# A decoder layer on eight cores: four query/key slots with POOL's work in quarters, x loaded once with the bias by a product, a mask tile of five blocks

## The chip, the cores and the metric

One Trainium2 chip. The kernel runs on all 8 cores, each with one sequence of the batch (512 tokens of 256 features); no core talks to another. The metric is device time in microseconds (us) of the slowest core.

## The reference

Float32 throughout. Per sequence `x` (512x256) and context `ctx` (512x256):

```python
x = x + attention(layernorm(x))       # 16 heads of 16; see below
x = x + mlstm(layernorm(x), ctx, ctx) # 4 heads of 64: gates from [q, k, v], decay matrix D by
                                      # cumulative log forget gates, C = q k^T / 8 * D, normalised,
                                      # h = C v, then a norm for each head
x = x + experts(layernorm(x))         # 8 experts 256 -> 1024 -> 256, relu, weighted by a sigmoid
                                      # gate where it is over 0.5; all tokens go through all experts
```

The attention mixes two parts. With q, k, v = x Wqkv + b, random features q' = exp(q P - |q|^2/2 - max) + 1e-4 and k' likewise (24 per head), and the window mask `keep = (j <= i) & (j >= i - 128)`:

```python
l_scores = q k^T * SCALE + mask                  # local softmax within the window
global_qk = relu(q' k'^T * SCALE + mask)         # features within the window, subtracted
global_out = q' cumsum(k' v)                     # features over all the past
g_log_norm = log(q' cumsum(k') - sum(global_qk)) + q_stab + k_stab
log_norm = logaddexp(logsumexp(l_scores), g_log_norm)
out = (softmax(l_scores - log_norm) - global_qk * g) v + global_out * g   # g = exp(stabs - log_norm)
return out @ out_w.T + out_b
```

## The kernel before, in words

**Tiles and stages.** The 512 tokens are four chunks of 128 (`NT`). TensorE works into eight PSUM banks (A0 to E), and a list written out by hand (`prologue_groups`, `attention_groups`, `late_groups`) says which group of products uses which bank in which order; `begin` waits for the bank's last reader, `end` tells that the bank is full. Each engine has its own program, in an order also written by hand, and they meet by semaphores.

*Prologue.* x is loaded in four chunks into `xh`; VectorE takes mean and variance (`stats`, L1011 and L1014), POOL the reciprocal root (`rsqrt`, L630 and L631), VectorE normalizes (L1018). TensorE turns each chunk (`turn_x1`, L1469), ScalarE copies it (L783), TensorE projects it (`project`, L1480), VectorE adds the bias `bqkv_bc` (`add_bias`, L1042), TensorE turns queries and keys (`turn_qk`, L1488), ScalarE rounds them to a high part (`qk_high`, L791) and VectorE takes the low part (`qk_low`, L1054). Both parts lie in `qkhl`, which has two slots: chunk t uses slot t % 2, so `qk_high(2)` and `qk_high(3)` wait until the store of chunk t - 2 to `qk_dram` has landed. POOL squares queries and keys (`squares`, L682) and VectorE sums them (L1058). `random_features` (L1498) gives the exponents of the features, `key_logits` (L1075, L1078) and `query_logits` finish them. SP loads the stored parts back as stacks of rows (L527) for the dot products of three terms, and likewise the features (stores L535, loads L546).

*Attention.* For each chunk c eight steps of two heads: scores of the next chunk (`scores`, L1531 the mask by a product with the identity, L1536 the dots), feature scores of this one (`feature_scores`, L1547), maxima and exponentials, POOL's sum (L748), transposes (L1557), products with v (L1568), and `sum_features` (L1522) for the next chunk.

*Between.* The last chunk's projection and residual (`residual`, L1177), the gates of the mLSTM (`gates`: L1193, L1194, the scans L1196 and L1201), its products, `head_out` (L1236 to L1244), `normalize_head` (L1259, L1263) and the third layernorm. Beside it the first experts' weights are split in a high part (ScalarE, L892) and a low part: six pieces of 128x1024 by POOL (`weights_low`, L715), the others by VectorE (L1304).

*Experts.* 64 steps of an up product (L1756), two relu passes on ScalarE (L991, L993), a low part on VectorE (L1430) and a down product (L1776); `accumulate` (L1342) adds an expert's result to x1. At the end four stores on SP's queue (L608).

**Fillers.** `FILLERS` lists products without a use (L1456 with `ident`, L1458 with the mask) that TensorE runs ahead of a group, 16 ahead of the first transposes (`x1T` 0) and 20 ahead of the first feature product (`sg` 0 0), among others.

**Constants.** POOL makes masks and constants by memset and select (`make`, `select`), SP loads 12 small arrays (L557 to L562), ScalarE's queue loads the weights `wqkv` in two parts (L768, L772) and, between them, `proj` eight times into `pd` (L771). POOL's `finish_constants` waits for the 12 loads and stands between `squares(1)` and `squares(2)`. x is loaded a second time, whole, into `x_in` (L563), to which POOL adds the output bias (L740).

## Time and profile before

| what | us |
|---|---|
| runs | 395.38, 399.01, 430.48 (median 399.01) |
| profiled execution, its own time | 394.49 |
| its span, slowest core (4) | 392.7 |
| spans of the eight cores | 391.2 to 392.7 |
| busy: TensorE, VectorE, ScalarE, POOL | 353.4, 231.4, 201.1, 96.1 |

The span runs from the first to the last instruction of a core; the profiled execution's own time is 1.8 us longer. TensorE is busy for 90% of the span, fillers counted. Rows of a timeline are: start, duration, engine, line, operation, output and inputs, and in brackets the idle time before it and what ended it. In PE's rows x8 stands for eight instructions that follow one another.

### The profile page before, as it was taken

Reading aid. Unit: us, or ns where it says so; the run is one execution under the profiler, and the core shown is the slowest. Engines: PE = TensorE matmul, PEld = TensorE weight load, DVE = VectorE, ACT = ScalarE, POOL = GpSimd, SP = SyncE. Lnnn points to the kernel's source line nnn. Section 1 sums busy time; section 2 is a strip of 40 time slices with the busy share of each in tenths; the row PEclk is TensorE's granted clock in tenths of the full one; section 3 lists DMA queues with packets and bytes.
Section 4 is the critical chain, followed back from the end, with each engine's and each line's share of the span. In section 5 each row is a group of like instructions: output and inputs, shape, how many; then the busy total and the mean of one; then the engine's idle time right before and its main releaser. Section 6 shows DMA issues by size and latency. Waiting matters only on the chain.

```text
span 392.7 us, 6491 instructions; the slowest of 8 cores (391.2 to 392.7 us)
## 1 busy us (share of the span) xinstructions
PE 353.4 (90%) x2381; PEld 303.6 (77%) x2381; DVE 231.4 (59%) x493; ACT 201.1 (51%) x448; POOL 96.1 (24%) x121
## 2 busy tenths in 40 slices
PE   6977779679888879886999999999999999999995
PEld 6575576567675668765999989989899898989894
DVE  4578966277587694787566544564645626464423
ACT  3314657257474444313834436765666656656441
POOL 7842722035274455452521000000000000000000
PEclk9986998959999999999999999999999999999999
DMA  7555898974496320311110001543150423300001
GB/s 170 172 142 155 182 145 190 123 150 103 118 207 127 99 90 2 108 55 53 56 53 3 2 0 55 152 117 108 54 156 6 143 72 107 108 1 2 1 2 53
DMA packets 48879, 35.77 MB, mean 91 GB/s; under 512 B 7752, under 2 KB 46416, under 8 KB 48848
## 3 DMA queue, kind: packets, MB, share of 16 engines
q1 hardware_dynamic: 48048, 34.56, 36.1%
q10 hardware_dynamic: 800, 0.80, 0.7%
q8 instruction: 19, 0.31, 0.3%
q14 instruction: 12, 0.10, 0.1%
HBM read 28.53 MB, written 6.82 MB: 90 GB/s over the span
## 4 chain that ended last, share of the span: by engine, by line
PE 64%; DVE 14%; DMA 5%; ACT 5%; issue 4%; POOL 4%; SPq 3%; POOLq 0%; ACTq 0%; DVEq 0%
PE bankA L1756 10%; PE bankB L1776 7%; PE bankC L1776 6%; PE bankC L1756 6%; PE bankB L1756 6%; PE bankE L1776 4%; PE bankD L1776 4%; PE bankC L1557 2%; DMA split<-f_dram 2%; PE bankD L1667 2%; ACT E L821 2%; PE bankE L1522 2%; DMA xh<-in_x 2%; SPq L527 1%; PE bankD L1568 1%
## 5 line engine op out<-in xcount | busy, mean ns | idle before, releaser
L1430 DVE TENSOR_TENSOR hidr<-kf,hidr 128x512 fp32r<-128x512 f32 x64 | 45.1, 704 | 86.5 <-ACT kf L993 86.3
L748 POOL TENSOR_TENSOR E<-E,GP 128x512 f32<-128x512 f32 (+1 forms) x32 | 37.3, 1171 | 59.6 <-DVE GP L1146 59.3
L1756 PE MATMUL bankA<-qkhl,split 128*128 128x512 f32 (+1 forms) x192 | 44.0, 367 | 0.0
L991 ACT ACTIVATE hidr<-bankA,b1p 128x512 fp32r<-128x512 f32 (+1 forms) x32 | 20.3, 634 | 37.4 <-PE bankA L1756 37.4
L1756 PEld LDWEIGHTS bankA<-qkhl,split 128*128 128x128 f32 x192 | 31.3, 189 | 4.9 <-issue 0.3
L1776 PEld LDWEIGHTS bankB<-split,hidr 128*128 128x128 f32 x240 | 32.0, 189 | 3.4 <-DVE hidr L1430 1.4
L1776 PE MATMUL bankB<-split,hidr 128*128 128x256 f32 x240 | 33.9, 282 | 0.7 <-DVE hidr L1430 0.7
L1776 PE MATMUL bankC<-split,hidr 128*128 128x256 f32 x240 | 33.9, 282 | 0.0
L1776 PEld LDWEIGHTS bankC<-split,hidr 128*128 128x128 f32 x240 | 31.0, 191 | 0.1
L963 ACT ACTIVATE GP<-bankC 128x512 f32<-128x512 f32 (+1 forms) x32 | 17.4, 545 | 25.7 <-PE bankC L1557 25.4
L1756 PE MATMUL bankB<-qkhl,split 128*128 128x256 f32 (+1 forms) x144 | 28.6, 340 | 1.2 <-DVE qkhl L1276 1.2
L1756 PE MATMUL bankC<-qkhl,split 128*128 128x256 f32 (+1 forms) x144 | 28.6, 341 | 0.0
L991 ACT ACTIVATE hidr<-bankC,b1p 128x256 fp32r<-128x256 f32 (+1 forms) x24 | 14.0, 583 | 26.5 <-PE bankC L1756 26.5
L1146 DVE SCALAR_TENSOR_TENSOR GP<-bankB,aa,win 128x256 f32<-128x256 f32 (+1 forms) x64 | 25.4, 442 | 2.5 <-PE bankB L1547 2.4
L821 ACT ACTIVATE E<-bankA,nmx 128x256 f32<-128x256 f32 x48 | 22.3, 473 | 6.9 <-DVE nmx L1121 6.9
L1756 PEld LDWEIGHTS bankB<-qkhl,split 128*128 128x128 f32 x144 | 21.5, 188 | 4.5 <-issue 2.1
L1756 PEld LDWEIGHTS bankC<-qkhl,split 128*128 128x128 f32 x144 | 21.6, 189 | 2.6 <-issue 0.3
L991 ACT ACTIVATE hidr<-bankB,b1p 128x256 fp32r<-128x256 f32 (+1 forms) x24 | 13.9, 579 | 16.3 <-PE bankB L1756 16.3
L1776 PEld LDWEIGHTS bankD<-split,hidr 128*128 128x128 f32 x144 | 20.1, 189 | 2.6 <-DVE hidr L1430 0.6
L1776 PE MATMUL bankE<-split,hidr 128*128 128x256 f32 x144 | 21.2, 283 | 0.0
L1776 PE MATMUL bankD<-split,hidr 128*128 128x256 f32 x144 | 21.1, 283 | 0.0
L1121 DVE TENSOR_REDUCE nmx<-bankA 128x2 f32<-128x512 f32 x24 | 16.4, 685 | 7.6 <-PE bankA L1536 7.3
(307 smaller groups left out, 736.6 us busy)
## 6 DMA issues: line engine op xcount, KB each, us to landing
wraw<-in_w SPq DMA_DIRECT2D x16, 512.0 KB, 3.7
split<-f_dram SPq DMA_DIRECT2D x48, 96.0 KB
f_dram<-split SPq DMA_DIRECT2D x16, 256.0 KB, 4.1
qk_tm<-in_w SPq DMA_DIRECT2D x8, 512.0 KB, 3.7
wqkv_sb<-in_w SPq DMA_DIRECT2D x8, 512.0 KB, 4.4
split<-qk_dram SPq DMA_DIRECT2D x48, 64.0 KB, 3.0
qk_dram<-qkhl SPq DMA_DIRECT2D x4, 512.0 KB, 4.4
xh<-in_x SPq DMA_DIRECT2D x4, 128.0 KB, 4.7
```

The source lines that it names most:

```text
L748: nc.gpsimd.tensor_tensor(e, e, GW[:, u % 2, :, 0:slots(c), :], ALU.add).then_inc(p_ready, 1)
L821: ins = nc.scalar.activation(E2[c % 2][:, h, 0:slots(c), :], src[:, 0:slots(c), :], ACT.Exp, bias=nmx[:, h:h + 1], accum_out=sume[:, h:h + 1])
L963: nc.scalar.activation(PT[:, s % 2, :, 0:a, :], src, ACT.Copy).then_inc(evac_of("pT", c, s - 2), 1)
L991: nc.scalar.activation(hidr[:, n % RING, 0, i * w:(i + 1) * w], bank("up", n)[:, i * w:(i + 1) * w], ACT.Relu, bias=b1p[:, e, k:k + 1])
L1121: nc.vector.tensor_reduce(nmx[:, 2 * u:2 * u + 2], src, AX.X, ALU.max, negate=True).then_inc(nmx_ready, 1)
L1146: ins = nc.vector.scalar_tensor_tensor(GW[:, u % 2, i, 0:slots(c), :], src[:, 0:slots(c), :], aa[:, h:h + 1], win[:, c % 2:c % 2 + slots(c ...
L1430: nc.vector.tensor_tensor(hidr[:, n % RING, 1, :], hid[:, n % RING, :], hidr[:, n % RING, 0, :].bitcast(F32), ALU.subtract).then_inc(hid_s ...
L1522: ins = nc.tensor.matmul(dst[:, :], w[:, :], kf[:, j, :, :].rearrange("p h m -> p (h m)"), start=j == 0, stop=j == c)
L1557: ins = nc.tensor.transpose(dst[:, o:o + P], E2[c % 2][:, 2 * u + i, k, :], ident[:, :])
L1667: ins = nc.tensor.matmul(dst[:, i * (XD + 1):(i + 1) * (XD + 1)], slot[:, c0:c0 + P], ctx_in[:, tc, h, :], start=tc == 0, stop=tc == sc)
L1756: ins = nc.tensor.matmul(dst[:, o:o + chunks * P], w1p[e % 2][w][:, c, k * P:(k + 1) * P], x3[s][:, c, tokens], start=m == 0, stop=m == le ...
L1776: ins = nc.tensor.matmul(dst, hidr[:, n % RING, s, o + t * P:o + (t + 1) * P], w2p[e % 2][w][:, k, :], start=k == 0 and m == 0 and t % 2 = ...
```

## The change

It has parts that touch the prologue, the low parts of the weights, and the end.

- `qkhl_late` gives chunks 2 and 3 slots of their own in the memory of `E1`, which attention uses from chunk 1 on; the wait of `qk_high` for the stores goes, and `scores_exp(1, 0)` waits for the stores of chunks 2 and 3 instead.
- `weights_low` on POOL makes four instructions of 128x256 of each one of 128x1024.
- x is loaded once, in chunks, into `x_in`; VectorE normalizes from there to `xh`, and POOL adds the bias to `x_in` in four pieces.
- The bias `bqkv` is loaded as one row (ScalarE's queue), spread over the partitions by two products with a row of ones, and copied to `bqkv_bc` by ScalarE. The weights' load waits for the first chunk of x. `proj` is loaded on SP's queue, ahead of the 12 constants.
- `ones` (now 256 wide) is made ahead of the identity and serves as `ones_row` too.
- `maskr` has five blocks of 128 columns, so that the mask product of the scores reads four that follow one another.
- Fillers: 5 instead of 16 ahead of `x1T` 0, 10 instead of 20 ahead of `sg` 0 0.
- The last `accumulate` waits for two of the four chunks first (`last_down`), and the four stores of the result are shared out between SP's and ScalarE's queues.

```diff
+BIAS_PARTS = ((0, 2 * D), (2 * D, D))
+POOL_PARTS = 4
+    g.extend([(("bias", 0), "D"), (("bias", 1), "E")])
-FILLERS = {("x1T", 0): 16, ("sg", 0, 0): 20, ("sg", 1, 0): 20,
+FILLERS = {("x1T", 0): 5, ("sg", 0, 0): 10, ("sg", 1, 0): 20,
...
-        maskr = sb("maskr", [P, 3, P], F32R)
+        maskr = sb("maskr", [P, 5, P], F32R)
-        ones = sb("ones", [P, P])
+        ones = sb("ones", [P, HL])
-        ones_row = sb("ones_row", [36, HL])
+        with ExitStack() as prologue:
+            qkhl_late = prologue.enter_context(nc.sbuf_tensor("qkhl_late", [P, 2, 2, 4, P], F32R))
+        qkhl_of = [qkhl[:, t, :, :, :] for t in range(2)] + [qkhl_late[:, t, :, :, :] for t in range(2)]
+        bias_row = E1[0:1, :, :, :].rearrange("p a b c -> p (a b c)")[:, 8 * L - 3 * D:8 * L]
...
             for t in range(NT):
-                sp.dma_start(xh[:, t, :], x[0, t * P:(t + 1) * P, :]).then_inc(ln1_loaded[t], 16)
-            sp.dma_start(bqkv_bc[:, :], bqkv.partition_broadcast(P)).then_inc(bqkv_loaded, 16)
+                sp.dma_start(x_in[:, t, :], x[0, t * P:(t + 1) * P, :]).then_inc(x_loaded[t], 16)
             sp.wait_ge(consts_made, 3)
+            for h in range(HP):
+                sp.dma_start(pd[DH * h:DH * h + DH, h, 0:M], proj).then_inc(proj_loaded, 16)
...
-            sp.dma_start(x_in[:, :, :], x[0, :, :].rearrange("(t p) d -> p t d", p=P)).then_inc(x_loaded, 16)
...
-            for t in range(NT):
+            for t in (0, 2):
                 sp.wait_ge(acc_done, t + 1)
                 sp.dma_start(out[0, t * P:(t + 1) * P, :], x1[:, t, :]).then_inc(out_stored, 16)
...
             make(nc.gpsimd.memset(mhalf[:, :], -0.5))
+            make(nc.gpsimd.memset(ones[:, :], 1.0))
...
-            make(nc.gpsimd.memset(ones_row[:, :], 1.0))
-            make(nc.gpsimd.memset(ones[:, :], 1.0))
...
                 pool.wait_ge(w_high, PIECES * e + j + 1)
-                nc.gpsimd.tensor_tensor(piece(e, 1, j), raw[j], piece(e, 0, j).bitcast(F32), ALU.subtract)\
-                  .then_inc(w_split_pool, 1)
+                for q in range(POOL_PARTS):
+                    cols = slice(q * PCOLS // POOL_PARTS, (q + 1) * PCOLS // POOL_PARTS)
+                    ins = nc.gpsimd.tensor_tensor(piece(e, 1, j)[:, cols], raw[j][:, cols], piece(e, 0, j)[:, cols].bitcast(F32),
+                                                  ALU.subtract)
+                ins.then_inc(w_split_pool, 1)
...
-            pool.wait_ge(x_loaded, 16)
-            nc.gpsimd.tensor_tensor(x_in[:, :, :], x_in[:, :, :], bo_bc[:, :].unsqueeze(1).to_broadcast([P, NT, D]), ALU.add)\
-              .then_inc(xb_ready, 1)
+            pool.wait_ge(ln1_ready, NT)
+            for t in range(NT):
+                nc.gpsimd.tensor_tensor(x_in[:, t, :], x_in[:, t, :], bo_bc[:, :], ALU.add).then_inc(xb_ready, 1)
...
+            act.dma_start(bias_row, bqkv.rearrange("(o n) -> o n", o=1)).then_inc(bias_loaded, 16)
+            act.wait_ge(x_loaded[0], 16)
             act.dma_start(wqkv_sb[:, :, 0:2 * D], wq[:, :, 0:2 * D]).then_inc(wqk_loaded, 16)
-            act.wait_ge(consts_made, 1)
-            for h in range(HP):
-                act.dma_start(pd[DH * h:DH * h + DH, h, 0:M], proj).then_inc(proj_loaded, 16)
             act.dma_start(wqkv_sb[:, :, 2 * D:3 * D], wq[:, :, 2 * D:3 * D]).then_inc(wv_loaded, 16)
...
                 wait_full(act, "qkT", t)
-                if t >= 2:
-                    wait_full(act, "xdk", t - 2)
-                    act.wait_ge(qk_stored[t - 2], 16)
-                nc.scalar.activation(qkhl[:, t % 2, 0, :, :], bank("qkT", t)[:, :].rearrange("p (j n) -> p j n", j=4),
+                nc.scalar.activation(qkhl_of[t][:, 0, :, :], bank("qkT", t)[:, :].rearrange("p (j n) -> p j n", j=4),
...
+                if (c, u) == (1, 0):
+                    for t in range(2, NT):
+                        act.wait_ge(qk_stored[t], 16)
+                        wait_full(act, "xdk", t)
...
+            for i, (o, n) in enumerate(BIAS_PARTS):
+                wait_full(act, "bias", i)
+                nc.scalar.activation(bqkv_bc[:, o:o + n], bank("bias", i)[:, 0:n], ACT.Copy).then_inc(evac_of("bias", i), 1)
             act.wait_ge(ident_ready, 1)
...
+            for t in (1, 3):
+                act.wait_ge(acc_done, t + 1)
+                act.dma_start(out[0, t * P:(t + 1) * P, :], x1[:, t, :]).then_inc(out_stored, 16)
...
                 dst = begin("s", c, u)
                 nc.tensor.matmul(dst[:, :], identr[:, :],
-                                 maskr[:, c % 2:c % 2 + 2, :].unsqueeze(1).to_broadcast([P, 2, 2, P]),
+                                 maskr[:, c % 2:c % 2 + 4, :].rearrange("p i n -> p (i n)"),
...
+                        if n == len(FFN_STEPS) - 1 and t == 1:
+                            ins.then_inc(last_down, 1)
...
             pe.wait_ge(ident_ready, 1)
+            pe.wait_ge(bias_loaded, 16)
+            for i, (o, n) in enumerate(BIAS_PARTS):
+                end(nc.tensor.matmul(begin("bias", i)[:, 0:n], ones[0:1, 0:P], bias_row[:, o:o + n], start=True, stop=True), "bias", i)
             turn_x1(0)
```

## Rows read from the trace of the kernel before

**Rows 1.** The chain of waits, core 4: start us, us, what.
```profile
2.17 5.96 DMA xh<-in_x
...
17.09 1.05 POOL sqt L682
...
20.07 5.10 DMA qk_dram<-qkhl
...
48.85 3.50 PE bankB L1458 x20
...
97.04 1.72 PE bankE L1522 x4
```
**Rows 2.** Core 0: its span and mean granted clock, then a row of its chain.
```profile
core 0: 391.2 us, clock 0.973
...
95.14 1.72 PE bankE L1522 x4
```
**Rows 3.** The timeline of core 4, 0 to 18 us.
```profile
1.33 4.52 ACTq L771 DMA_DIRECT2D E<-in_proj  x8
...
3.15 3.51 POOL L644 MEMSET split<- 80x4096 f32 x1
...
9.61 0.76 PE L1469 MATMUL bankA<-ident,xh 128*128 128x128 f32 x4 [1.52 <-DVE xh L1018]
...
9.71 0.74 POOL L631 TENSOR_TENSOR rstd<-shifted,mhalf 128x2 f32<-128x2 f32 x1
...
10.29 0.46 SPq L562 DMA_DIRECT2D bo_bc<-in_bo  x1
...
17.93 0.21 ACT L924 ACTIVATE wgh<-wg_sb 128x16 fp32r<-128x16 f32 x1
```
**Rows 4.** The timeline of core 4, 22 to 30 us.
```profile
22.57 0.60 PE L1488 MATMUL bankE<-ident,qk_tm 128*128 128x128 f32 x4
...
24.10 0.55 DVE L1078 TENSOR_REDUCE mk<-kf 128x16 f32<-128x384 f32 x1
...
25.28 0.60 ACT L791 ACTIVATE qkhl<-bankE 128x512 fp32r<-128x512 f32 x1 [3.67 <-DMA qk_dram<-qkhl]
25.98 0.69 DVE L1054 SCALAR_TENSOR_TENSOR qkhl<-bankE,qkhl 128x512 fp32r<-128x512 f32 x1 [1.32 <-ACT qkhl L791]
...
26.72 0.38 PE L1498 MATMUL bankC<-pdh,qkhl 128*128 128x256 f32 x1 [2.03 <-DVE qkhl L1054]
...
29.50 0.56 DVE L1075 SCALAR_TENSOR_TENSOR kf<-sq,bankB 128x384 f32<-128x384 f32 x1 [1.20 <-PE bankB L1498]
```
**Rows 5.** Windows, core 4: PE, PEld, DVE, ACT, POOL busy, granted clock, DMA share, GB/s.
```profile
26.00:36.00 10.00, 6.96 (x29) 5.54 (x29) 8.24 (x20) 2.38 (x7) 2.47 (x2) 0.72 0.71 198
...
48.00:60.00 12.00, 8.77 (x57) 8.00 (x58) 8.01 (x19) 6.79 (x26) 4.47 (x5) 1.00 1.12 149
```
**Rows 6.** The features' tensor in memory (f_dram), 44 to 80 us: from issue to landing.
```profile
DMA to landing us min/median/max: 2.4/3.6/4.4
```
**Rows 7.** The page's DMA issues, the weights' first part: KB, us to landing.
```profile
wqkv_sb<-in_wqkv ACTq DMA_DIRECT2D x1, 512.0 KB, 4.5
```
**Rows 8.** The timeline of core 4 where POOL and VectorE meet.
```profile
53.31 0.72 POOL L748 TENSOR_TENSOR E<-E,GP 128x256 f32<-128x256 f32 x1 [3.56 <-DVE GP L1146]
...
137.63 0.41 DVE L1194 TENSOR_TENSOR E<-E 4x256 f32<-4x256 f32 x1
...
160.61 2.33 DVE L1238 TENSOR_TENSOR nrm<-nrm,gT 128x4 f32<-128x4 f32 x1
...
169.27 3.00 DVE L1263 SCALAR_TENSOR_TENSOR x<-xh,rstd_h,x 128x64 f32<-128x64 f32 x4
...
179.48 2.77 DVE L1196 TENSOR_TENSOR_SCAN E<-ones_row,E 4x256 f32<-4x256 f32 x1
```
**Rows 9.** The timeline of core 4, the last 5 us.
```profile
388.64 0.88 DVE L1342 SCALAR_TENSOR_TENSOR x<-bankB,wtok,x 128x256 f32<-128x256 f32 x2 [1.79 <-PE bankC L1776]
389.15 1.81 SPq L608 DMA_DIRECT2D out_dram<-x  x4
```

More of the change, by code:

```diff
@@ L265, in decoder_kernel @@
         ident_ready, proj_loaded, proj_split = sem("ident_ready"), sem("proj_loaded"), sem("proj_split")
-        wqk_loaded, wv_loaded, bqkv_loaded = sem("wqk_loaded"), sem("wv_loaded"), sem("bqkv_loaded")
+        wqk_loaded, wv_loaded, bias_loaded = sem("wqk_loaded"), sem("wv_loaded"), sem("bias_loaded")
         masks_ready, masks_drawn, gate_high = sem("masks_ready"), sem("masks_drawn"), sem("gate_high")
         qkv_cleared, stacks_cleared, cx_cleared = sem("qkv_cleared"), sem("stacks_cleared"), sem("cx_cleared")
-        x_loaded, xb_ready = sem("x_loaded"), sem("xb_ready")
-        ln1_loaded = [sem("ln1_loaded%d" % t) for t in range(NT)]
+        xb_ready = sem("xb_ready")
+        x_loaded = [sem("x_loaded%d" % t) for t in range(NT)]
         ctx_loaded, ctxt_loaded = sem("ctx_loaded"), sem("ctxt_loaded")
@@ L919, in _ @@
             act.wait_ge(masks_drawn, 1)
-            for dst, src in ((identr[:, :], ident[:, :]), (maskr[:, :, :], maskf), (selr[:, :, :], self32)):
+            for dst, src in ((identr[:, :], ident[:, :]), (maskr[:, 0:3, :], maskf), (maskr[:, 3:5, :], maskf[:, 1:3, :]), (selr[:, :, :], self32)):
                 nc.scalar.activation(dst, src, ACT.Copy).then_inc(consts_ready, 1)
@@ L1054, in qk_low @@
                 nc.vector.scalar_tensor_tensor(
-                    qkhl[:, t % 2, 1, :, :], bank("qkT", t)[:, :].rearrange("p (j n) -> p j n", j=4), SCALE ** 0.5,
-                    qkhl[:, t % 2, 0, :, :].bitcast(F32), ALU.mult, ALU.subtract).then_inc(evac_of("qkT", t), 1)
+                    qkhl_of[t][:, 1, :, :], bank("qkT", t)[:, :].rearrange("p (j n) -> p j n", j=4), SCALE ** 0.5,
+                    qkhl_of[t][:, 0, :, :].bitcast(F32), ALU.mult, ALU.subtract).then_inc(evac_of("qkT", t), 1)
                 dve.wait_ge(sq_ready, t + 1)
@@ L1195, in gates @@
                                              ALU.subtract))
-                link(nc.vector.tensor_tensor_scan(rows[0:4, R_F, cols], ones_row[32:36, :], rows[32:36, R_MIN, cols],
+                link(nc.vector.tensor_tensor_scan(rows[0:4, R_F, cols], ones[32:36, :], rows[32:36, R_MIN, cols],
                                                   rows[0:4, R_F, q - 1:q] if half else 0.0, ALU.mult, ALU.add))
@@ L1339, in accumulate @@
                         n = FIRST_STEP[u] + unit_steps(u)
-                        dve.wait_ge(down_full, n)
+                        if u == len(UNITS) - 1 and t == 0:
+                            dve.wait_ge(last_down, 1)
+                        else:
+                            dve.wait_ge(down_full, n)
                     a = x1[:, first + t, :]
@@ L1349, in accumulate @@
                     wait_evac(dve, "down", u, (chunks - 1) // 2)
-            dve.wait_ge(bqkv_loaded, 16)
+            wait_evac(dve, "bias", 0)
+            wait_evac(dve, "bias", 1)
             add_bias(0)
@@ L1457, in fill @@
                     else:
-                        nc.tensor.matmul(bank(*name)[:, 0:3 * P], identr[:, :], maskr[:, :, :].rearrange("p i n -> p (i n)"),
+                        nc.tensor.matmul(bank(*name)[:, 0:3 * P], identr[:, :], maskr[:, 0:3, :].rearrange("p i n -> p (i n)"),
                                          start=True, stop=True)
@@ L1497, in random_features @@
                         for i, (s, w) in enumerate(prods):
-                            ins = nc.tensor.matmul(dst[:, j * 256:(j + 1) * 256], qkhl[:, t % 2, s, j0 + j, :],
+                            ins = nc.tensor.matmul(dst[:, j * 256:(j + 1) * 256], qkhl_of[t][:, s, j0 + j, :],
                                                    w[:, :, :].rearrange("p h m -> p (h m)"),
@@ L1520, in sum_features @@
                 for j in chunks:
-                    w = wdT if j == c else wpT if j == c - 1 else ones
+                    w = wdT if j == c else wpT if j == c - 1 else ones[:, 0:P]
                     ins = nc.tensor.matmul(dst[:, :], w[:, :], kf[:, j, :, :].rearrange("p h m -> p (h m)"),
@@ L1808, in _ @@
             pe.wait_ge(kmax_diag, 1)
-            end(nc.tensor.matmul(begin("mkB")[:, 0:H], ones[0:H, :], kdg[:, :], start=True, stop=True), "mkB")
+            end(nc.tensor.matmul(begin("mkB")[:, 0:H], ones[0:H, 0:P], kdg[:, :], start=True, stop=True), "mkB")
             scores(0, 1)
```

16 lines of the change are left out of this document (8 added, 8 removed).

## Prediction

> **What bounds the kernel now.** I read the spans of all cores first, then the chain of waits, then the timeline of each stretch that the change touches, and last the windows. The feed-forward part, from about 184 us to the end, is TensorE without a gap (TensorE is busy for 90% of the whole span). Everything before it is a chain of short steps in which engines and DMAs take turns, so an edit there counts only if it moves the step that ends last.
>
> The chain of the slowest core [rows 1] is the map. It starts with the load of x, whose last chunk lands at 2.17 + 5.96 = 8.13. It then runs through POOL's masks and memsets to the squares at 17.09, and through the store of the second query/key chunk, issued at 20.07 and landed at 25.17. Twenty fillers on TensorE follow at 48.85. One check says how far a shift ahead of that carries. On core 4 the product L1522 of the third attention step stands at 97.04 and the core's span is 392.7. On core 0 it stands at 95.14 of 391.2 [rows 1, 2]. The rest takes 295.7 and 296.1 us, so what is won before 97 us arrives at the end almost whole.
>
> **The prologue, part by part.**
>
> *x loaded once, weights held back.* The first 8 us carry x, 512 KB of weights and 384 KB of a bias spread over the partitions. After the change x goes alone, the weights follow its first chunk, the spread bias is gone (3 KB and two products instead), and so is the second load of x. But POOL is then the bound: its memset of the stacks runs 3.15 to 6.66 [rows 3], and 256 columns of `ones`, now ahead of it, add some 0.3. The two reciprocal square roots take 1.03 and 1.10 us (the second ends at 10.45 [rows 3]), so they now end near 8.0 and 9.0. The first transposes go from 9.61 to 8.5 (1.1 earlier), POOL's masks from 10.45 to 9.0. POOL also loses a memset of `ones_row` and the late one of `ones`, 0.45 in all. Its squares start at 15.2 instead of 17.09: 1.9 earlier. VectorE, which waits for them, is then 1.5 to 1.8 earlier from 18 us on.
>
> *Four query/key slots.* ScalarE's high part of chunk 3 starts at 25.28, 3.67 us idle for the store of chunk 1, though TensorE had filled its bank at 23.17 [rows 4]. With a slot of its own it starts when the bank is full, 22.0 with the shift above. Late next is VectorE, busy with the logits of chunk 1 until 23.2 (24.65 less 1.45). So its low part starts at 23.2 instead of 25.98 [rows 4]: 2.8 earlier. The last random features on TensorE start at 26.72 after 2.03 us idle, and run at the lower clock of 1.2 GHz: the 12 products take from 26.72 to 29.4, and 26 to 36 has a mean of 0.72 [rows 4, 5]. Now they start at 23.9 with no idle time before them; at full clock they need half, some 1.4. They end at 25.4, VectorE gets to the key logits of chunk 3 at 25.75 instead of 29.50: 3.75 earlier. If the clock falls all the same, they end at 26.6 and the gain is 2.9. I take 3.7.
>
> *What this costs.* The eight small loads of `proj` took ScalarE's queue 4.52 us [rows 3] and go to SP, ahead of the 12 loads of constants; the last of those is issued at about 14.3 instead of 10.29 to 10.75. When they land no row shows; ScalarE used one at 17.93 without waiting [rows 3], so at most 7.2 us after the issue, and the fastest DMA of the features' tensor takes 2.4 [rows 6]. That makes 16.7 to 21.5, and I take 18.3, nearer to that tensor's median of 3.6. POOL wants them at 17.2, and has queued behind them the squares of chunks 2 and 3, with 2.0 us of slack to VectorE. So 18.3 costs nothing, 21.5 costs 2.3. SP's stores queue behind these issues, but are wanted only from 15.2. ScalarE gets two bias copies (0.6 and 0.4) ahead of its 1.9 us clear, in time it spent on issuing; a fourth constant copy (0.4) delays its high part of chunk 1 by 0.4, under a VectorE that comes at 17.6. The weights for the first product, issued at about 4.1 and not 0.8, take 4.5 [rows 7]: 8.6, wanted at 9.5. If late, all projections stand behind them, and each us costs up to one.
>
> *Up to the attention loop.* From 29.50 to the store of the first features at 39.49 VectorE sets the pace with ScalarE, then SP's issues and the DMAs; none of it changes, so 3.7 stays. The first feature product starts at 52.35, right behind 20 fillers that took 3.50 [rows 1]. Ten go, 1.75 us. But its features' last load is issued at about 48.1, and 3.6 more [rows 6] is 51.7. The bounds are 0 and 1.75; I take 0.3. The mask product reads four contiguous blocks instead of a repeated pair: the same 512 columns, hence 0. The bias on x in four pieces on POOL lies beside TensorE's fillers: 0. The second half of the load of query/key stacks is a queue of DMAs fed by the same issues and moves with it. Sum ahead of 97 us: 3.7 + 0.3, less 0.1 for the tail of it that is lost, 3.9. Bounds 2.0 (constants late, clock halved) and 5.5 (all fillers' time is gained, and no half clock at 80).
>
> **POOL's work in quarters.** Six low parts of weights on POOL take 2.36 to 2.51 us each. While one runs, a VectorE instruction with two inputs from SBUF stands still: L1238 on 4 columns takes 2.33, a group of four small L1263 takes 3.00, the scan L1196 takes 2.77 [rows 8]; L1171 at 154.96 is the fourth of the kind. Only the first quarter need now be waited for. A 128x256 one took 0.72 [rows 8], so four take 2.9 rather than 2.4. But the next instruction with two SBUF inputs meets the next quarter. The trace has one such alternation: at 137.63, between two POOL instructions, VectorE's L1194 ran in its normal 0.41, and its successor waited for the second. So:
> - at 154.96 L1171 is freed by 1.7, but behind it TensorE has 16 fillers until 157.3 and its transposes start at 157.78: 0.5;
> - at 160.61 L1238 is freed by 1.6, and of the small steps after it up to two meet a quarter: 0.3 to 1.6, I take 0.9;
> - at 169.72 nine such instructions follow one another, so all four quarters are still paid for: between -0.4 and 0.3, I take -0.2;
> - at 179.48 the scan is freed by 1.9, the next scan and L1203 meet a quarter each; TensorE's mask rows come 0.5 to 1.2 earlier, I take 0.9;
> - the last two lie beside a TensorE that has no gap: 0.
>
> Sum 2.1, bounds 0.4 and 3.6.
>
> Here the Trainium skill speaks, beside the rows. Its page "SBUF — State Buffer", section "Who interferes with whom", says that the pair of ports which VectorE and GpSimd share is locked for a whole instruction by whoever issues first, that two SBUF inputs are enough to want it, and that a plain tensor_scalar may want it too. By that L1240, a tensor_scalar, would lose a quarter as well and the second bullet would be 0.3; the reciprocal would not. The trace agrees on the lock with two inputs (2.33 us); no row shows a tensor_scalar against a POOL subtraction.
>
> **The end.** VectorE's last four additions start at 388.64, after the whole last step; the first two need only bank B, full at about 387.8. So they start 0.8 earlier, and four of 0.44 end at 389.6 instead of 390.3. Four stores issued one by one on SP took 1.81 [rows 9]; on two queues the last is issued as soon as its data are there, 389.65 instead of 390.5. Gain 0.8 (0.5 to 1.1).
>
> **The sum.** 3.9 + 2.1 + 0.8 = 6.8. The profiled execution took 394.49 (span 392.7, and 1.8 around it): 387.7. Its time is 0.9 under the lowest run shown and 4.5 under the median 399.01; I add 0.9 and predict 388.6.
>
> **Rivals.**
> 1. *Late constants or weights take the place of the removed waits.* For: eight more issues on SP, and the weights held back by 3.3 us. Against: 2 us of slack, and less to load. The prologue gains 1.5 to 2.0, the middle 1.5, the end 0.8: 4.0, so 391.4.
> 2. *More is won.* For: core 0 gets to L1522 1.9 us before core 4 with the same program. A prologue with no half clock (5.5), VectorE meeting only one quarter each (3.5) and 0.8 make 9.8: 385.6.
> 3. *The clock takes it all back: slower.* The place is the wait for the first feature load near 48 us, where 10 fillers no longer cover 1.4 us of idle time, and the first projections, with 5 fillers instead of 16. TensorE is busy 8.77 of 12 us from 48 to 60 at a clock of 1.00 [rows 5]; at 0.5 that work takes 8.8 more, 3.2 of it in its gaps: +5.6. The projections' four passes of 0.43 take 1.7 more, and of the next chunk at half clock I count 2. Against 6.8 that is 9.3 - 6.8 = +2.5: 397.9. It decides from 7 us of added TensorE time on. For: the clock fell after 2.03 us idle. Against: it has fallen in the kernel before too (means of 0.72 in one stretch, 0.973 over core 0), and both cores still end within 1.5 us of each other. The Trainium skill's page "TensorE: Matmul & The Clock Gate", section "What's actually happening", says that throttled is the resting state and that activity lifts it; by that this rival is what cutting fillers risks.
> 4. *The change doesn't do what it says*: chunk 3 waits for something else (VectorE's sums of squares), and the quarters are all paid for. Only the x load and the end are left, 1.1 + 0.8: 393.5.
>
> **Chances.** Forecast 0.52, rival 1 0.22, rival 2 0.14, rival 3 0.05, rival 4 0.07. Faster by over 2% (about what a measurement of this kernel can tell from no change) needs 7.9 us: rival 2 and some 0.35 of the forecast's own spread, 0.32. Slower by over 2% is the far part of rival 3, 0.03. The rest, 0.65, is within 2%. The range takes in rivals 1 and most of 2: 384.0 to 393.3.
>
> **What would show each step.** Transposes of x at 8.5 and squares at 15.2; ScalarE's high part of chunk 3 near 22 with no DMA before it, key logits of chunk 3 near 25.8; the first constants' use on POOL before 18.5; the first feature product near 48.2, behind a DMA and not fillers; L1522 near 93 us; four VectorE waits under 0.9 us where 2.3 to 2.8 stood; the last addition's end some 6.8 us earlier. Wrong it would be if the low part of chunk 3 started after 24.5, if POOL's constants came after 19.5, or if the granted clock lay at 0.5 from 48 to 60.

## The result and the profile after

| | before | after |
|---|---|---|
| median of the runs, us | 399.15 (395.38 to 430.48, 10 runs) | 394.29 (392.44 to 395.76, 10 runs) |
| profiled execution, its own time | 394.49 | 392.64 |
| its core spans | 391.2 to 392.7 | 388.0 to 390.9 |

The ratio is 0.9897 with a 95% interval of 0.9862 to 0.9932: some 1% faster, where 2.6% was forecast. The range, 384.0 to 393.3, missed 394.29. The ratios leave disturbed runs out; "core span" below is the median over all cores of a kernel's runs whose mean granted clock was over 0.955. It is 391.6 to 392.2 us for the kernel before (four sets of runs) and 388.8 and 388.0 for the changed one (two sets): 3.5 us or so gained, against 6.8 forecast.

Cores of the profiled execution after (core 5 is read below, its page is the slowest core's):

```profile
core 5: 390.9 us, clock 0.964
...
core 7: 388.0 us, clock 0.973
```

The timeline of core 5 after, 0 to 30 us (start, duration, engine, line, operation, names, shapes, count, idle time and what ended it):

```profile
2.42 2.07 PE L1805 MATMUL bankD<-E,ones 1*128 1x512 f32 x2 [2.42 <-POOLq L647]
...
5.27 2.50 PE L1474 MATMUL bankA<-ident 128*128 128x128 f32 x10
...
8.41 1.11 PE L1487 MATMUL bankA<-ident,xh 128*128 128x128 f32 x4 [0.64 <-DVE xh L1032]
...
9.67 6.31 PE L1498 MATMUL bankB<-wqkv_sb,E 128*128 128x512 f32 x8
...
13.56 0.69 DVE L1056 TENSOR_TENSOR qk_tm<-bankB,bqkv_bc 128x512 f32<-128x512 f32 x1 [2.44 <-PE bankB L1498]
...
15.18 1.04 POOL L687 TENSOR_TENSOR sqt<-qk_tm 128x512 f32<-128x512 f32 x1 [0.18 <-POOL wpT L670]
...
17.79 0.34 POOL L676 TENSOR_TENSOR gk<-gk,gkv 128x72 f32<-128x72 f32 x1
...
24.55 0.60 ACT L795 ACTIVATE qkhl_late<-bankE 128x512 fp32r<-128x512 f32 x1 [1.25 <-PE bankE L1506]
...
25.81 0.69 DVE L1068 SCALAR_TENSOR_TENSOR qkhl_late<-bankE,qkhl_late 128x512 fp32r<-128x512 f32 x1
...
28.35 0.55 DVE L1089 SCALAR_TENSOR_TENSOR kf<-sq,bankB 128x384 f32<-128x384 f32 x1 [0.20 <-PE bankB L1516]
```

The transposes stand at 8.41 and POOL's squares at 15.18, as forecast; POOL uses the constants at 17.79, and ScalarE's high part of chunk 3 no longer names a DMA (compare [rows 3, 4]). But the first eight projections take 6.31 us. Before they took 3.67 on six cores of eight. The weight loads between them lie 0.85 us apart at the lower clock (10.65, 11.51) and 0.43 apart at the higher; at 0.85 eight take 6.8. So most of them ran at 1.2 GHz, and what follows waits for TensorE. (I read the clock here by that spacing. The granted clock of the window from 9 to 13 us reads 1.00 on this core, though the loads in it lie 0.85 apart; on core 2 before, where it reads 0.50 from 13 to 16 us, the loads lie 0.85 apart too: 13.47, 14.32, 15.18.)

The chain of waits on core 5 after, later:

```profile
46.95 5.36 DMA split<-f_dram
52.36 0.51 PE bankB L1565 x2
...
73.05 5.06 PE bankB L1476 x20
...
98.47 1.72 PE bankE L1540 x4
```

and, of the same core, the ten fillers ahead of the first feature product and the window in which the first feature products lie:

```profile
48.84 3.16 PE L1476 MATMUL bankB<-maskr,identr 128*128 128x384 f32 x10
...
48.00:60.00 12.00, 8.47 (x46) 7.17 (x46) 6.49 (x17) 6.34 (x22) 3.36 (x6) 0.83 1.11 149
```

The first feature product stands at 52.36 behind a DMA, not fillers. But the DMA ends its wait only 0.35 us after the fillers: ten of them took 3.16 us here, where twenty took 3.50 to 3.66 before. The granted clock from 48 to 60 us is 0.83 where it was 1.00 [rows 5], the 20 fillers at 73.05 take 5.06 us where they took 3.64 on core 4 before (start 70.49), and the sums at L1540 stand at 98.47 where L1522 stood at 95.14 and 97.04 [rows 1, 2]. At 97 us nothing is left of the lead.

POOL's quarters, core 5, 156 to 180 us, and the end (compare [rows 8, 9]):

```profile
156.19 3.05 POOL L722 TENSOR_TENSOR split<-wraw,split 128x256 fp32r<-128x256 f32 x4 [1.04 <-ACT split L900]
156.43 0.78 DVE L1185 TENSOR_TENSOR cc<-cc,stt 128x256 f32<-128x256 f32 x1
...
161.33 0.70 DVE L1252 TENSOR_TENSOR nrm<-nrm,gT 128x4 f32<-128x4 f32 x1
162.07 0.66 DVE L1254 TENSOR_SCALAR nrm<-nrm 128x4 f32<-128x4 f32 x1
162.76 0.18 DVE L1255 RECIPROCAL nrm<-nrm 128x4 f32<-128x4 f32 x1
...
168.86 1.34 DVE L1277 SCALAR_TENSOR_TENSOR x<-xh,rstd_h,x 128x64 f32<-128x64 f32 x4
...
170.24 2.25 DVE L1273 SCALAR_TENSOR_TENSOR xh<-xh,mv_h,onw_bc 128x64 f32<-128x64 f32 x4
...
178.78 1.10 DVE L1210 TENSOR_TENSOR_SCAN E<-ones,E 4x256 f32<-4x256 f32 x1
...
386.77 0.88 DVE L1359 SCALAR_TENSOR_TENSOR x<-bankB,wtok,x 128x256 f32<-128x256 f32 x2 [1.08 <-PE bankB L1794]
387.28 1.14 SPq L614 DMA_DIRECT2D out_dram<-x  x2
387.56 0.87 DVE L1359 SCALAR_TENSOR_TENSOR x<-bankC,wtok,x 128x256 f32<-128x256 f32 x2
387.68 1.15 ACTq L1015 DMA_DIRECT2D out_dram<-x  x2
```

The instructions and the group that took 2.33 to 3.00 us now take 0.70 to 1.34, but one group of L1273 went from 0.87 to 2.25: it pays for quarters.

### The profile page after: what moved, and what is told of

Its sections match the earlier page's. It is cut to its first block, busy times and chain, and to the rows that moved or that the text cites. A ratio compares the mean times of both kernels' runs of the same rounds, so it can differ in the third digit from the quotient of the medians.

```text
span 390.9 us, 6460 instructions; the slowest of 8 cores (388.0 to 390.9 us)
## 1 busy us (share of the span) xinstructions
PE 355.7 (91%) x2353; PEld 303.3 (78%) x2353; DVE 227.7 (58%) x493; ACT 202.6 (52%) x451; POOL 100.2 (26%) x141
## 4 chain that ended last, share of the span: by engine, by line
PE 70%; DVE 12%; ACT 5%; SPq 3%; POOL 3%; issue 3%; DMA 3%; POOLq 0%; DVEq 0%
PE bankA L1774 10%; PE bankB L1794 7%; PE bankB L1774 6%; PE bankC L1794 6%; PE bankC L1774 6%; PE bankE L1794 4%; PE bankD L1794 4%; PE bankC L1575 3%; PE bankB L1498 2%; SPq L533 2%; ACT E L829 2%; PE bankD L1685 2%; PE bankB L1476 2%; PE bankE L1540 2%; PE bankD L1586 1%
## 5 line engine op out<-in xcount | busy, mean ns | idle before, releaser
L1549 PE MATMUL bankA<-maskr,identr 128*128 128x512 f32 x24 | 14.6, 607 | 7.7 <-DMA split<-qk_dram 6.3
```

The lines of the kernel that those rows point to most:

```text
L1549: nc.tensor.matmul(dst[:, :], identr[:, :], maskr[:, c % 2:c % 2 + 4, :].rearrange("p i n -> p (i n)"), start=True, stop=False, skip_group ...
```

## The experiments

One core's row is no measure of the prologue: on one kernel the cores differ there by 2 to 7 us. So each kernel's profile was read at the same four places on all eight cores, and the medians stand here: how long the first eight projections take, the start of the key logits of chunk 3, the start of the first feature product, and the end of the sums L1522 (or L1540) near 97 us. "Middle" is the time from there to VectorE's first low part of an expert step. "Core span" is over all runs, as above; behind it stands that of the kernel before on the same chip, since the runs were made on several chips (for the first look at the changed kernel it is not on record).

| kernel | eight projections | key logits | first feature product | sums end | middle | core span | kernel before, same chip |
|---|---|---|---|---|---|---|---|
| before | 3.67 | 29.3 | 52.3 | 97.8 | 87.15 | 391.6-392.2 |  |
| after | 5.2 | 27.3 | 51.5 | 98.6 | 84.19 | 388.8 | - |
| after, second look (e5) | 6.0 | 28.0 | 51.5 | 97.5 | 84.17 | 388.0 | 391.7 |
| e1 bias by DMA, 16 fillers | 3.67 | 26.3 | 49.7 | 95.6 | 84.16 | 386.4 | 392.2 |
| e9 bias by DMA, 5 fillers | 5.5 | 27.6 | 51.1 | 97.5 | 85.59 | 388.8 | 391.6 |
| e2 16 fillers, then products | 5.4 | 29.9 | 53.1 | 100.3 | 84.19 | 390.6 | 392.2 |
| e3 after, 20 fillers ahead of `sg` | 5.1 | 27.1 | 51.5 | 97.6 | 84.19 | 388.2 | 392.2 |
| e13 after, two slots | 5.5 | 27.6 | 50.4 | 97.3 | 85.60 | 388.6 | 391.9 |
| e14 e1, two slots | 3.67 | 26.9 | 50.1 | 95.6 | 84.20 | 387.2 | 391.9 |
| e15 before, four slots | 3.67 | 26.9 | 50.6 | 95.8 | 87.17 | 390.8 | 391.9 |
| e12 before, x and bias | 5.7 | 27.7 | 50.7 | 97.1 | 87.15 | 391.7 | 391.6 |
| e6 before, quarters | 3.67 | 28.7 | 52.7 | 97.9 | 84.18 | 389.4 | 391.7 |
| e8 before, the end | 3.67 | 28.7 | 52.1 | 97.7 | 87.17 | 391.0 | 391.7 |
| e10 e1, 20 fillers ahead of `sg` | 3.67 | 25.9 | 49.7 | 95.9 | 84.15 | 387.6 | 391.6 |
| e11 e10, split behind the addition | 3.67 | 25.6 | 50.0 | 95.5 | 84.16 | 386.6 | 391.6 |
| e4 after, POOL's parts whole | 5.4 | 27.4 | 51.0 | 97.0 | 88.61 | 390.5 | 392.2 |
| e7 before, four slots, first look | 3.67 | 28.2 | 52.0 | 99.8 | 93.1 | 390.0 | 391.7 |
| e16 e11, 10 fillers ahead of `sg` | 3.67 | 26.3 | 50.1 | 97.3 | 88.8 | 386.7 | 391.9 |

The medians of the middle of e4, e9 and e13 hold a half clock stretch on some of their cores (the other cores have 87.1 to 87.2 in e4, 84.1 to 84.2 in e9 and e13). In the profiles of e7 and e16 all or half of the cores lay at a granted clock near 0.90, so that the columns behind the first are longer by that.

### What keeps the first projections slow (e1, e2, e9)

```diff
-FILLERS = {("x1T", 0): 5, ...
+FILLERS = {("x1T", 0): 16, ...
-            act.dma_start(bias_row, ...)
+            act.dma_start(bqkv_bc[:, :], bqkv.partition_broadcast(P)).then_inc(bias_loaded, 16)   # behind the first weights
-                end(nc.tensor.matmul(begin("bias", i)[:, 0:n], ones[0:1, 0:P], ...
```

> After, with the bias spread by a DMA again (on ScalarE's queue, behind the first part of the weights), no bias products, and 16 fillers instead of 5 ahead of the first transposes. Theory A (the lead is lost to TensorE's clock: bias products of one row and 5 fillers leave it at 1.2 GHz through the projections): the first eight projections of a core take 3.7 us in most cores instead of 4.7 to 6.3, key logits of chunk 3 start near 26.3 instead of 28.4, and the kernel is 1 to 2.5 us faster than after, about 392. Theory B (the lead is lost later, to DMAs that land at 52 us whatever the start was): the projections are faster all the same, but the first feature product still starts at 52.3 and the time stays at 394.

> The changed kernel with the bias spread by a DMA behind the first weights (no bias products, no copies of them on ScalarE), but with the 5 fillers of the changed kernel ahead of the first transposes. Theory A (the number of fillers decides whether the first projections run at the full clock): they run at 1.2 GHz, the eight take 5 to 7.4 us as in the changed kernel, the key logits of chunk 3 stand at 27 to 28 us, and the median of the core spans is 387.5 to 389. Theory B (the products with a single row were what left TensorE at the low clock): the eight take 3.7 us, key logits at 26.3, core spans 386.4 as with 16 fillers and a DMA.

e9 is e1 with 5 fillers. The timeline of core 5 of e1:

```profile
2.42 5.42 PE L1469 MATMUL bankA<-ident 128*128 128x128 f32 x32 [2.42 <-POOLq L646]
...
8.42 0.77 PE L1482 MATMUL bankA<-ident,xh 128*128 128x128 f32 x4 [0.58 <-DVE xh L1028]
...
9.42 3.67 PE L1493 MATMUL bankB<-wqkv_sb,E 128*128 128x512 f32 x8 [0.24 <-ACT E L789]
...
21.67 0.60 ACT L794 ACTIVATE qkhl_late<-bankE 128x512 fp32r<-128x512 f32 x1 [1.25 <-PE bankE L1501]
```

and of e9:

```profile
2.42 2.50 PE L1469 MATMUL bankA<-ident 128*128 128x128 f32 x10 [2.42 <-POOLq L646]
...
8.42 1.12 PE L1482 MATMUL bankA<-ident,xh 128*128 128x128 f32 x4 [3.50 <-DVE xh L1028]
...
9.67 5.99 PE L1493 MATMUL bankB<-wqkv_sb,E 128*128 128x512 f32 x8
...
24.24 0.60 ACT L794 ACTIVATE qkhl_late<-bankE 128x512 fp32r<-128x512 f32 x1 [1.25 <-PE bankE L1501]
```

(A filler with `ident` is two instructions in the rows.) With 16 fillers TensorE is busy until 7.84 and its projections run at 2.4 GHz (3.67 to 3.70 on all eight cores); with 5 it stops at 4.92 and they take 4.8 to 6.3. Theory A held: the fillers decide, and taking them away costs 2.4 us of core span (388.8 against 386.4). The two kernels ran on different chips; against the kernel before on the same chip e1 gains 5.8 us and e9 2.8, so 3.0. The smallest of these readings is 1.4, of e13 and e14, two kernels on one chip that differ in the fillers and in how the bias is spread (the slots wait of e14, below, is in it). The number is no sure switch: of the 56 cores in the profiles of kernels with 5 fillers three still took 3.67 us, while all 40 of those with 16 fillers and the bias by DMA took 3.67 to 3.70; and in the kernel before, with 16, the two cores that took 5.37 were the ones on which TensorE had sat idle for 2.96 and 3.13 us between the fillers and the transposes. The span of e9 is that of the changed kernel: the products with a single row neither helped nor cost a measurable amount beyond that. The median of e1's runs was 392.08 us, of e9's 394.4.

> After, with 16 fillers ahead of the bias products instead of 5 behind them. Theory A: the fillers raise the clock before 9 us, the eight projections take 3.7 us, but the transposes stand behind fillers and products until about 9.5 instead of 8.4, so key logits of chunk 3 come 0.5 to 1.5 us earlier than in after and the time is 393 to 394. Theory B: no change of the time beyond 0.5 us. If it is only the number of busy microseconds ahead of the projections that counts, and not what the products are, this and after would show the same clock.

e2 keeps the products and puts 16 fillers ahead of them. Its core span is 1.8 over the changed kernel's (median of the runs 395.87). Core 4 of e2:

```profile
9.56 1.91 ACT L784 ACTIVATE cxT<-ident 128x2048 f32<-128x2048 f32 x1
11.36 0.66 ACT L790 ACTIVATE E<-bankA 128x256 f32<-128x256 f32 x2
11.89 5.37 PE L1498 MATMUL bankB<-wqkv_sb,E 128*128 128x512 f32 x8 [2.11 <-ACT E L790]
...
12.50:15.50 3.00, 3.00 (x5) 1.29 (x4) 0.14 (x1) 0.00 (x0) 2.52 (x9) 0.50 0.56 152
```

The products came at 7.65, so ScalarE's two copies of the bias and its clear of 1.91 us, which stands behind them, now lie ahead of its copies of x. TensorE waited 2.11 us for them, and its granted clock in the projections was 0.50 again (the last row; on two of the eight cores they took 3.67 all the same). So e2 missed what I had expected of it: neither the 3.7 us of most cores nor the 393 to 394. It shows a second cost that the bias by a product can have: it puts ScalarE's first work behind TensorE. In the changed kernel itself that cost is not paid, as ScalarE's clear is over at 7.56 (core 5), ahead of the transposes.

### The slots and the earlier start remove one wait (e7, e15, e12, e13, e14)

e7 and e15 are the kernel before with `qkhl_late` alone; e12 is the changed kernel without slots, quarters and end; e13 the changed kernel and e14 the kernel e1, each with two slots:

```diff
-        qkhl_of = [qkhl[:, t, :, :, :] for t in range(2)] + [qkhl_late[:, t, :, :, :] for t in range(2)]
+        qkhl_of = [qkhl[:, t % 2, :, :, :] for t in range(NT)]
...
+                if t >= 2:
+                    wait_full(act, "xdk", t - 2)
+                    act.wait_ge(qk_stored[t - 2], 16)
```

> The kernel before with four query/key slots and nothing else; fillers, x and bias as before. ScalarE's high part of chunk 3 starts near 23.2 instead of 25.28, with no DMA before it, and the key logits of chunk 3 at 27.3 to 27.8 instead of 29.50. Theory (the DMA queues between 36 and 52 us take the lead away, since the feature loads queue behind context and query/key traffic that used to be done): L1522 of the third attention step moves by under 0.7 us and the kernel gains 0 to 0.7 us, ratio 0.998 to 1.000. Rival (the lead is carried, and in the changed kernel only TensorE's clock lost it): L1522 1.5 to 2 us earlier on the mean of the cores, ratio 0.995 to 0.996.

> The kernel before with four slots alone, once more, since the first look at it fell on cores with a granted clock of 0.90. Theory: key logits of chunk 3 at 28.2 (median of the cores) instead of 29.3, the first feature product 0.5 to 1.1 us earlier than 52.3, the end of L1522 of the third attention step at 96.3 to 97.2 instead of 97.8, core spans 390.0. Rival (the DMA queues take the lead away behind 38 us): end of L1522 within 0.3 of 97.8.

> The changed kernel without the slots, the quarters and the end: what is left over the kernel before is x loaded once, the bias by products, proj on SP's queue, the mask tile and fewer fillers. By difference of the medians of core spans: the changed kernel gained 3.4 to 3.7 us over the kernel before, quarters alone 2.3 to 2.7, slots alone 1.7, the end alone 0.7 to 0.9. Theory (this part costs, because the projections run at the low clock): core spans 0.5 to 1.5 us above those of the kernel before, the eight projections 4.7 to 6.3 us instead of 3.7. Rival (it is neutral, and the slots' gain is what does not add up): within 0.3. My prediction's size was 1.1 us gained from the earlier transposes.

> The changed kernel with two query/key slots as before; all else as changed. In the run with x and bias alone ScalarE's high part of chunk 3 waited for TensorE's bank (23.94), not for the store of chunk 1, though it had no slots of its own. Theory (the other edits had already taken the store's wait away, so that the slots and the earlier start were the same gain counted twice): high part of chunk 3 at 23.5 to 24.2 behind TensorE, key logits of chunk 3 at 27.3 to 28.0, core spans within 0.5 us of the changed kernel's 388.0 to 388.8. Rival (slots are worth in the changed kernel the 1.7 us that they gave alone): core spans 389.7 or more.

> The kernel with the bias by a DMA and 16 fillers ahead of the first transposes (projections at the full clock, core spans 386.4), with two query/key slots. There TensorE fills the bank of chunk 3 at 22.4 instead of 23.4 or later. Theory (slots pay only if TensorE is early enough): the store of chunk 1 now decides again, the high part of chunk 3 starts at 22.9 to 23.7 behind a DMA, key logits of chunk 3 0.3 to 1.0 us later than the 26.3 with four slots, core spans 386.6 to 387.5. Rival: no difference in key logits (26.3) either.

e7's profile fell on cores at a clock of 0.90; its core span was 390.0, e15's 390.8. So slots alone are worth 1 to 1.7 us, with the sums at 95.8, 2.0 earlier: the lead is carried, against my theory for e7. x and bias alone are worth nothing in core span (391.7 against 391.6), though the key logits are 1.6 earlier. By the metric itself e12 was even slower: the ratio of the slowest cores is 1.0116 (1.0066 to 1.0166), clear of 1. Its slowest core stood 5.8 us above the median core, against 3.3 in the runs of the kernel before beside it (means of the undisturbed runs); why was not found, and with four runs it may be chance. And in the changed kernel the slots are worth nothing: 388.6 without, 388.0 and 388.8 with them. The row of ScalarE's high part of chunk 3 says why. Core 0 of e12, with two slots:

```profile
23.94 0.60 ACT L796 ACTIVATE qkhl<-bankE 128x512 fp32r<-128x512 f32 x1 [1.25 <-PE bankE L1497]
```

It waits for TensorE, as it does on seven of e13's cores. The slowed projections had pushed the filling of that bank behind the store's landing. Core 5 of e14, where the projections are fast:

```profile
23.15 0.60 ACT L795 ACTIVATE qkhl<-bankE 128x512 fp32r<-128x512 f32 x1 [1.22 <-DMA qk_dram<-qkhl]
```

Here the store decides again (on all eight cores), the key logits are 0.6 later than in e1 and the core span 0.8 longer. So slots pay where TensorE is early; in the kernel before, with its projections at 3.67 on most cores, they pay as well (e15).

### The clock behind 48 us (e3, e10, e11, e16)

e3 and e10 have `("sg", 0, 0): 20` instead of 10; e11 and e16 move VectorE's split of the random matrix behind `add_bias(0)`.

> After, with 20 fillers ahead of the first feature product again instead of 10. If the cut of these fillers costs later clock (mean 0.83 from 48 to 60 us and 0.71 from 60 to 76 in after against 1.00 and 0.89 before), this version shows means of 0.9 to 1.0 there, reaches L1540 of the third step 0.5 to 1.5 us earlier and takes 393.3. If the fillers only stood in the way, it takes 394.3 to 395.5, as before's fillers ended 0.3 to 3 us after their features had landed.

> The changed kernel with the bias by a DMA, 16 fillers ahead of the first transposes and 20 ahead of the first feature product. The first two gave core spans of 386.4 (median). The 20 fillers alone gave 388.2 against 388.0 to 388.8 of the changed kernel. Theory A (the lead that reaches the first feature product is worth keeping the clock for): the mean granted clock from 48 to 60 us is 0.95 or more instead of 0.87, but the fillers end at 50.4 instead of 48.9, so that 0.7 us of the lead is lost at once: core spans 386 to 387, no gain over 10 fillers. Theory B (the low clock behind 48 us costs more than that): core spans under 385.7.

> The kernel of the run before this one, with VectorE's split of the random matrix (waits for the loads of proj, which now stand on SP's queue) moved behind the first addition of the bias. Theory: in the kernel with the bias by a DMA the first addition started at 13.25 though TensorE had filled its bank near 11.5, since VectorE stood waiting for proj until 11.87 and then split it; behind the addition it costs nothing there, the first addition starts at 11.5 to 12.0, the squares and all that follows 0.8 to 1.3 us earlier, key logits of chunk 3 near 25.2, core spans 0.8 to 1.2 under the run before this one. Rival: TensorE and POOL are late anyway (POOL's squares of chunk 1 wait for the second addition, which does not move), and nothing is gained: within 0.3.

> Bias by a DMA, 16 fillers ahead of the first transposes, VectorE's split of the random matrix behind the first addition, and 10 fillers ahead of the first feature product. With 20 of them it gave core spans of 386.6 and key logits of chunk 3 at 25.6. Theory (the fillers' end at 49.9 is then what the first feature product waits for, so half of them give a little back): first feature product at 49.0 to 49.5 and core spans 385.8 to 386.4. Rival (the low clock behind it takes that back): 386.4 to 387.

The mean clock of the eight cores from 48 to 60 us was 1.00 before, 0.88 after and 0.95 in e3. It bought nothing: the sums end at 97.6 in e3, between the two looks at the changed kernel, and e10's core span is 1.2 us over e1's, on another chip. So the ten fillers that the change took away there show no cost, and no clear gain either (e16's 19 undisturbed cores have 386.7 with ten, e11 386.6 with twenty). In e11 the first addition of the bias stands at 11.48 on five cores, where its median in e1 was 13.25:

```profile
11.48 0.69 DVE L1049 TENSOR_TENSOR qk_tm<-bankB,bqkv_bc 128x512 f32<-128x512 f32 x1 [1.02 <-PE bankB L1492]
```

`proj`, loaded on SP's queue, lands late enough to hold VectorE on most cores of e1, ahead of that addition. The move gained 1.0 over e10 on the same chip (386.6; median of the runs 391.22, the lowest of all kernels). The rest of e16's cores ran at a clock near 0.90 (median of the runs 400.08), so that it settles nothing more.

### Quarters and end (e4, e6, e8, e5)

e6 is the kernel before with the quarters alone, e4 the changed kernel with `POOL_PARTS = 1`, e8 the kernel before with `last_down` and two store queues.

> The kernel before with POOL's six low parts in quarters and nothing else. Theory (the quarters are the larger part of what the change won, and act alone): the stretch from POOL's part for the second expert to VectorE's first low part of an expert step shrinks from 31.2 to about 28.2 us, L1522 of the third attention step stays at a mean of 96.2 us, and the kernel gains 3.0 us, ratio 0.992 to 0.993. Rival (my prediction's size): 2.1 us, ratio 0.995. Second rival (only shorter waits on paper, TensorE's clock or fillers take it back): under 1 us, ratio 0.998 or more.

> After, with POOL's low parts in one piece of 128x1024 again. If the quarters are what gained 3.0 us between the first POOL part and the first expert step (31.2 us before, 28.2 after), this takes 31.2 us there again and the kernel 397.3. If the next quarters took back most of it, as the forecast had it (2.1 us), the stretch takes 30.3 and the kernel 396.4.

> The kernel before with only the end changed (the last accumulate waits for two of the four chunks first, four stores on two queues). Theory: the first of the last four additions starts about 1.0 us after the last step's products into bank B begin instead of 1.7, and the kernel gains 0.5 to 0.8 us, ratio about 0.998, which its interval will hardly tell from 1. Rival: the stores' completion sets the end, and nothing moves.

> The changed kernel once more, beside its single parts on one chip. No theory is at stake in it: ratio to the kernel before 0.990 again (0.986 to 0.993), L1540 of the third attention step at a mean of 96 to 97 us over the cores, the stretch from POOL's first part of the second expert's weights to the first expert step 28.2 us. It is the reference for the sum of the parts: if quarters, slots and end alone add up to more than it gained, the rest of the change (x loaded once, bias by a product, fewer fillers) costs.

e6's middle is 84.18 us against 87.15: 3.0 us, on every undisturbed core to a tenth, and the core span falls by 2.3 on the same chip. Against the changed kernel e4's core span is 390.5, 1.7 to 2.5 longer (median of the runs 398.88, where 397.3 was expected). Piece by piece, from the start of one of POOL's parts to the next (medians of eight cores, whole and in quarters): 5.84 and 5.10, 9.15 and 8.02, 9.76 and 9.47 (to the scan), 6.40 and 5.58 (scan to expert step). Two rows of core 1 of e6, the same as in the changed kernel:

```profile
159.16 0.70 DVE L1241 TENSOR_TENSOR nrm<-nrm,gT 128x4 f32<-128x4 f32 x1
159.89 0.66 DVE L1243 TENSOR_SCALAR nrm<-nrm 128x4 f32<-128x4 f32 x1
```

e8's ratio is 0.9959 (0.9905 to 1.0012), its core span 391.0 against 391.7 on the same chip. In its rows the first addition starts 1.01 after the last products into bank B began, where it was 1.73: 0.7 us. Its interval alone would not tell it from nothing.

e5 gave a ratio of 0.9835 (0.978 to 0.9889), and shows what sets the slowest core. Windows of core 7, whose span was 392.5, and then of core 0, with 388.8:

```profile
100.00:120.00 20.00, 17.77 (x122) 15.97 (x121) 12.52 (x30) 10.74 (x32) 7.00 (x7) 0.74 0.76 166
```

```profile
100.00:120.00 20.00, 17.14 (x148) 13.74 (x148) 13.53 (x30) 12.61 (x39) 8.93 (x7) 1.00 0.75 160
```

At a clock of 0.74 TensorE got through 122 products in the time in which core 0 did 148. Core 7's middle is 87.5 us, core 0's 84.2. In six of the changed kernel's ten runs the slowest core was over 2.5 us above the median core. The slowest core is the metric, so such a stretch is in most runs' time.

## Why the prediction was wrong

- **Prologue, 3.9 forecast, nothing came (97.8 to 98.6, and to 97.5 in the second look).** The step that failed first is that the random features of chunk 3 "start at 23.9 with no idle time before them" and the key logits stand at 25.75. It failed at its start: I moved the transposes and took for granted that the projections behind them would still take what they took, though 5 fillers instead of 16 stand ahead of them; the sum has no term for that. They took 5.2 and 6.0 (medians) for 3.67. I had the mechanism and its price among the rivals ("the projections' four passes of 0.43 take 1.7 more"), but tied it to a second place and gave both 0.05. The key logits came at 27.3 and 28.0. e1 against e9 shows the fillers alone: 2.4 us of core span, 3.0 against the kernel before on the same chips. The place that I thought decisive, 48 us, was not: e3 and e10 show no gain from 10 more fillers.
- **Two edits, one wait.** I added 1.5 to 1.9 us from the earlier start and the rest from the slots. Slots alone moved the key logits by 2.4 and x and bias alone by 1.6; together they moved them by 1.3 to 2.1. The slots' wait was already covered by the slow projections (e12, e13, e14). Where the projections are fast the forecast of this place comes out: with `proj` out of the way too, e11 has the key logits at 25.6, 3.7 earlier.
- **"3.7 stays" to the first feature product: the second step that failed.** It failed even with fast projections. Of 3.7 us at the key logits e11 has 2.3 left at the first feature product and 2.4 at 97 us; e1 has 2.5 and then 2.2 of its 3.0. So some 1.5 of the 3.9 would have been missing with the projections at full clock, and the rest, over 2, is what the slow ones took. In the changed kernel, of 1.3 to 2.1 us at the key logits 0.8 were left at the first feature product and -0.7 to 0.3 at 97 us. Part of it is gone before the fillers even begin: the medians of their start are 48.8 before, 48.2 and 48.0 in the two looks at the changed kernel, 46.8 in e1 and 46.2 in e11. What between 28 and 48 us takes it is open. For the loss behind 52 us the low clock was the suspect, but e3, with the clock at 0.95, did not recover it, and e1, with 0.87 there, lost only 0.3; this stays open too.
- **Constants, weights, transposes, squares:** right (8.41, 15.18, 17.79). Rival 1 did not happen in the changed kernel, since its slow projections end later than the wait for `proj` (at most 0.54 us, core 1). In e1 it did in another place: `proj` on SP's queue holds VectorE, where I had looked only at the constants behind it.
- **Quarters, 2.1 forecast, 3.0 measured.** By bullet: 0.5 forecast and 0.74 measured, 0.9 and 1.13, -0.2 and 0.29, 0.9 and 0.82. The third was the mis-sized term: the run of nine does meet all four quarters, but L1277 and L1273 together lose 1.85 us (1.34 and 2.25 less 0.87 each), where the one L1263 had lost 2.13 (3.00 less 0.87). The Trainium skill's page "SBUF — State Buffer", section "Who interferes with whom", says that tensor_scalar may contend as well; the rows agree, since L1254 took 0.66 where it had taken 0.17. My price by it, 0.3 for the bullet, was wrong: it took two further quarters of some 0.65 off the 1.6 us, and only L1254 met one, at 0.49 (0.66 less 0.17), so that 1.1 was left.
- **End, 0.8 forecast, 0.7 measured.**
- **The base.** I started from the profiled execution, 394.49, and added 0.9. All its cores lie within 1.5 us of each other, which is rare: in most runs one core at least stands 2.5 us or more above the median core, and the one of them whose windows are shown above, core 7 of e5, had half clock stretches that cost it some 3 us. From 394.49 less 3.5 us and with 0.9 added my own way leads to 391.9, and the median was 394.29. So 3.3 us of the miss are the effect and 2.4 the base. Why the slowest core stands further above the median core in the kernel before (6.2 us in the mean of the undisturbed runs beside e5, against 3.6 for the changed kernel) was not found; in the runs beside e9 it stood only 3.3 above.

## What to carry to other kernels

Fillers ahead of a stretch belong to that stretch: when an edit takes them away, price the work behind them at half clock first and count the gain after. Before two gains are added, take the first edit and ask what the wait of the second would then be behind; one kernel with each edit alone tells it. And start a forecast for the slowest of eight cores from the runs, not from an execution in which all eight were lucky.

## What the hardware showed that I had not expected

- TensorE worked from 2.42 to 7.77 us in the changed kernel (products with one row for 3.1 us, then ten filler passes), and yet its projections from 9.67 took up to 6.31 us (5.2, the median). With 32 filler passes over nearly the same time, in e1, they took 3.67 to 3.70. In e9, with the ten passes alone, they took 4.8 to 6.3: products of one row were no substitute for fillers here. The Trainium skill's page "TensorE: Matmul & The Clock Gate", section "What's actually happening", puts the cost of the start at under 1% of a typical span: these runs agree, with 2.4 of 389 us, 0.6% (e1 against e9), which is still more than the 2.1 that I forecast for the quarters.
- Two successive VectorE instructions each met a quarter of POOL's work (0.70 and 0.66 us for instructions of 0.16 and 0.17), the reciprocal behind them did not (0.18).
- Four quarters met one after the other cost VectorE less than the whole piece had: 1.85 us against 2.13, though POOL took 2.89 us for them where it took 2.48 (core 5 after, core 4 before).
